# Pairwise products of two batch rows in one matmul, and eleven tables looked up by one-hot matmul in every group but the first

**Profile.** How to read it: one execution, slowest core, us unless ns; L and a number is a source line. 1 busy time by engine, 2 the same in 40 slices (tenths; PEclk the granted TensorE clock), 3 DMA queues, 4 the chain that set the end, 5 groups by cost and what they waited for, 6 DMA issues and landing times.

```text
span 389.3 us, 15034 instructions
## 1 busy us (share of the span) xinstructions
PE 350.9 (90%) x6304; PEld 325.7 (84%) x6304; DVE 272.2 (70%) x1041; ACT 228.1 (59%) x494; POOL 276.6 (71%) x285
## 2 busy tenths in 40 slices
PE   0857759999799999999999999999999999999498
PEld 0856649998699979998889989998899989998377
DVE  2999986993479937894669927894679837972631
ACT  2468274755538555774847565764758465853623
POOL 4878777777777777777777777777777777772230
PEclk9999999999899999999999999999999999999779
DMA  7977253344222532225222532225222421221000
GB/s 260 382 225 232 79 165 80 84 137 102 56 77 59 161 89 63 73 60 153 54 79 61 166 85 71 57 66 145 57 80 62 146 59 50 59 58 30 6 13 2
DMA packets 20491, 38.39 MB, mean 99 GB/s; under 512 B 7048, under 2 KB 9288, under 8 KB 20424
## 3 DMA queue, kind: packets, MB, share of 16 engines
q0 software_dynamic: 8864, 17.37, 17.2%
q1 hardware_dynamic: 9472, 17.14, 13.7%
q10 hardware_dynamic: 2088, 2.92, 2.3%
HBM read 36.53 MB, written 0.01 MB: 94 GB/s over the span
## 4 chain that ended last, share of the span: by engine, by line
PE 68%; POOL 19%; issue 7%; DVE 3%; DMA 2%; ACTq 1%; ACT 0%; DVEq 0%
POOL rows L431 19%; PE fill_ps L470 18%; PE fill_ps L471 18%; PE pair_ps L486 10%; PE mlp_ps L498 8%; PE fill_ps L453 6%; PE mlp_ps L518 5%; DVE work L370 3%; ACTq L332 1%; DMA ids_sb<-ids_d 1%; PE mlp_ps L535 1%; PE fill_ps L509 1%; DMA rows<-tbl_d,ids_sb 1%; PE fill_ps L527 0%; PE mlp_ps L527 0%
## 5 line engine op out<-in xcount | busy, mean ns | idle before, releaser
L431 POOL DMA_INDIRECT rows<-tbl_d,ids_sb x264 | 269.2, 1020 | 83.4 <-issue 79.5
L723 DVE TENSOR_SCALAR one_hot<-hot_ids 128x256 fp32r<-128x256 f32 x760 | 185.5, 307 | 33.4 <-PE fill_ps L471 22.0
L470 PE MATMUL fill_ps<-one_hot,table_hi 128*128 128x256 f32 x760 | 191.1, 291 | 16.4 <-DVE one_hot L723 16.3
L471 PE MATMUL fill_ps<-one_hot,table_lo 128*128 128x256 f32 x760 | 186.4, 285 | 0.0
L470 PEld LDWEIGHTS fill_ps<-one_hot,table_hi 128*128 128x128 f32 x760 | 147.5, 194 | 18.0 <-issue 15.6
L471 PEld LDWEIGHTS fill_ps<-one_hot,table_lo 128*128 128x128 f32 x760 | 147.7, 194 | 0.2
L370 ACT COPY work<-pair_ps 26x112 f32<-26x112 f32 (+1 forms) x300 | 71.2, 237 | 60.4 <-PE pair_ps L486 57.2
L370 DVE COPY work<-pair_ps 26x112 f32<-26x112 f32 x212 | 54.9, 259 | 61.4 <-PE pair_ps L486 58.8
L598 ACT COPY et<-fill_ps 128x512 f32<-128x512 f32 (+1 forms) x72 | 76.4, 1193 | 3.1 <-PE fill_ps L453 2.8
L610 ACT COPY et<-fill_ps 128x512 f32<-128x512 f32 (+1 forms) x44 | 50.1, 1183 | 41.5 <-PE fill_ps L471 39.4
L486 PEld LDWEIGHTS pair_ps<-et 128*26 128x26 f32 x4096 | 45.3, 105 | 22.9 <-issue 14.7
(11 more groups left out here) (32 smaller groups left out, 62.5 us busy)
## 6 DMA issues: line engine op xcount, KB each, us to landing
hot_ids<-ids_hot_d SPq DMA_DIRECT2D x34, 256.0 KB, 3.7
rows<-tbl_d,ids_sb POOLq DMA_INDIRECT x264, 3.0
work<-tbl_d SPq DMA_DIRECT2D x5, 640.0 KB, 4.2
work<-tbl_d SPq DMA_DIRECT2D x4, 512.0 KB, 7.4
hot_ids<-ids_hot_d ACTq DMA_DIRECT2D x6, 256.0 KB, 7.8
w_sb<-w_d ACTq DMA_DIRECT2D x5, 256.0 KB
w_sb<-tbl_d SPq DMA_DIRECT2D x1, 640.0 KB, 3.9
w_sb<-tbl_d SPq DMA_DIRECT2D x1, 512.0 KB, 12.1
```

The source lines that it names most:

```text
L431: nc.gpsimd.indirect_dma_start(out=rows[:, t, c, :], out_offset=None, in_=tables[f], in_offset=bass.IndirectOffsetOnAxis(ap=ids_sb[:, tile ...
L470: nc.tensor.matmul(to, table_hi[:, CHUNK_AT[k] + c, :], hot, start=(c == 0), stop=False)
L471: last = nc.tensor.matmul(to, table_lo[:, CHUNK_AT[k] + c, :], hot, start=False, stop=(c == CHUNKS_OF[k] - 1))
L723: last = nc.vector.tensor_scalar(one_hot[:, (first + c - c0) % ONE_HOT_RING, :], ids, float(c), None, ALU.is_equal)
```

**Old kernel.**

| what | before |
|---|---|
| median of three runs | 391.4 us |
| the profiled execution | 391.13 us |
| its span | 389.3 us |
| TensorE (PE) busy | 350.9 us (90%) |
| VectorE (DVE) busy | 272.2 us (70%) |
| ScalarE (ACT) busy | 228.1 us (59%) |
| GpSimd (POOL) busy | 276.6 us (71%) |
| TensorE busy from 100 to 360 us | 98% |
| TensorE waits for a one-hot of VectorE (L723) | 16.3 us |
| TensorE waits for gathered rows | 7.1 us |
| weight load of the pairs, 26 columns, mean of one | 105 ns |
| weight load of the look-ups, 128 columns, mean of one | 194 ns |

**Task.**

```python
e = stack([tbl_f[ids[:, f]] for f in range(27)], axis=1)     # 2048 x 27 x 128
x = einsum('bfd,bgd->bfg', e, e)
z = x[:, TRIL_I, TRIL_J]                                     # 351 pairs below the diagonal
h = concatenate([z, dense_ctx], axis=1)                      # 367
h = maximum(h @ W_top1 + b_top1, 0)                          # 512
h = maximum(h @ W_top2 + b_top2, 0)                          # 256
y = h @ W_top3                                               # 1
# tables: 1,000 or 1,250 rows (17 small), 12,500 (9), 125,000 (1)
```

**Modification.** Two neighbouring batch rows are now the operands of one matmul. Each row of `et` is padded from 27 to 32 features (the padding is zeroed once), so that the weights are 58 columns (26 of one row, 6 that are not used, 26 of the next) and the moving side is 52 columns. The products of a row with itself are the diagonal blocks; the blocks between the two rows are not used. A matmul writes 58 of 64 output partitions, so two stand side by side instead of four, and a step of 64 rows has 32 matmuls instead of 64. Its products fill two banks instead of one, so both banks belong to one step, and a step waits until all earlier products are moved; the last step of the last group uses two banks of the fills instead. VectorE and ScalarE now take two strips each in every step (before, ScalarE had all four of step 2). Groups 1, 3 and 5 look up eleven tables instead of ten; the first group keeps ten. The ring of id buffers has five slots instead of six.

```diff
-N_HOT = [10, 10, 11, 10, 11, 10, 11, 11]
+N_HOT = [10] + [11] * 7
...
+ROWS_A_BANK = BANK_ROWS // 2
...
-IDS_RING = 6
+IDS_RING = 5
...
     if g == LAST:
-        shares = {"dve": (STRIPS, STRIPS, 0, STRIPS - 1), "act": (0, 0, STRIPS, 1)}
+        shares = {"dve": (STRIPS, STRIPS - 1, 2, 2), "act": (0, 1, 2, 2)}
     else:
-        shares = {"dve": (2, 2, 0, 2), "act": (2, 2, STRIPS, 2)}
+        shares = {"dve": (2, 2, 2, 2), "act": (2, 2, 2, 2)}
...
-        et = sb("et", [P, COLS, FEATURES])
+        et = sb("et", [P, COLS, STRIP])
...
+        def pair_psum(g, bank):
+
+            return fill_all[:, 2:4, :] if (g, bank) == (LAST, PAIR_BANKS - 1) else pair_ps[:, :, :]
...
             for s in strips:
-                frm = pair_ps[bank % 2][STRIP * s:STRIP * s + PAIR_COLS, 0:BANK_ROWS * PAIR_COLS].rearrange(
-                    "p (r g) -> p g r", r=BANK_ROWS)
-                at = bank // TILE_BANKS * P + s * STRIP + bank % TILE_BANKS * BANK_ROWS
+                frm = pair_psum(g, bank)[STRIP * s:STRIP * s + PAIR_COLS, :, 0:BANK_ROWS * PAIR_COLS].rearrange(
+                    "p b (r t g) -> p t g b r", t=2, g=PAIR_COLS)[:, s % 2]
+                at = bank // TILE_BANKS * P + s // 2 * 2 * STRIP + bank % TILE_BANKS * STRIP + s % 2
                 for q in range(STRIPS):
-                    last = copy(pair_cols[STRIP * q:STRIP * q + PAIR_COLS, place(q + 1)[1]:, at:at + BANK_ROWS],
-                                frm[:, q::STRIPS, :])
+                    last = copy(pair_cols[STRIP * q:STRIP * q + PAIR_COLS, place(q + 1)[1]:, at:at + STRIP - 1:2].rearrange(
+                        "p g (b r) -> p g b r", b=2), frm[:, q::STRIPS, :, :])
...
-                wait_moved(pe, BANK[step] - 1)
+                wait_moved(pe, BANK[step] - (1 if (g, bank) == (LAST, PAIR_BANKS - 1) else 0))
+                if (g, bank) == (LAST, PAIR_BANKS - 1):
+                    pe.wait_ge(fill_moved, len(FILL))
                 for r in range(BANK_ROWS):
-                    for s in range(STRIPS):
-                        row = t * P + s * STRIP + bank % TILE_BANKS * BANK_ROWS + r
-                        last = nc.tensor.matmul(
-                            pair_ps[bank % 2][32 * s:32 * s + PAIR_COLS, r * PAIR_COLS:(r + 1) * PAIR_COLS],
-                            et[:, row, 0:FEATURES - 1], et[:, row, 1:FEATURES], start=True, stop=True)
+                    for half in range(2):
+
+                        row = t * P + 2 * half * STRIP + bank % TILE_BANKS * STRIP + 2 * r
+                        to = pair_psum(g, bank)[2 * STRIP * half:2 * STRIP * half + STRIP + PAIR_COLS, r // ROWS_A_BANK,
+                                                r % ROWS_A_BANK * 2 * PAIR_COLS:(r % ROWS_A_BANK + 1) * 2 * PAIR_COLS]
+                        two = et[:, row:row + 2, :].rearrange("p r f -> p (r f)")[:, 0:STRIP + PAIR_COLS]
+                        last = nc.tensor.matmul(to, two, et[:, row:row + 2, 1:FEATURES], start=True, stop=True)
                 last.then_inc(pair_full, 1)
...
         def _(dve):
+            nc.vector.memset(et[:, :, FEATURES:].rearrange("p r f -> p f r"), 0.0).then_inc(pad_ok, 1)
```

More of the change, by code:

```diff
@@ L265, in build @@
         b1_sb, b2_sb, w3_sb = vectors[:, 0:K2], vectors[:, K2:K2 + M2], vectors[:, K2 + M2:K2 + 2 * M2]
-        y_row = sb("y_row", [1, COLS])
-        work = sb("work", [P, max(SLOTS + K2 + M2, (RAW_SLOTS - 1) * MAX_CHUNKS * DIM // COLS), COLS])
+        work = sb("work", [P, max(SLOTS + K2 + M2 + 1, (RAW_SLOTS - 1) * MAX_CHUNKS * DIM // COLS), COLS])
         pair_cols = work[:, 0:SLOTS, :]
@@ L272, in build @@
         work_flat = work[:, :, :].rearrange("p a b -> p (a b)")
+        y_row = work[0:1, SLOTS + K2 + M2, :]
         raw = [work_flat[:, s * MAX_CHUNKS * DIM:(s + 1) * MAX_CHUNKS * DIM] for s in range(RAW_SLOTS - 1)]
         raw.append(w1_sb[:, :, :].rearrange("p a b -> p (a b)"))
-        fill_ps = [ctx.enter_context(nc.psum_tensor(f"fill_ps{i}", [P, 512], F32)) for i in range(FILL_RING)]
-        pair_ps = [ctx.enter_context(nc.psum_tensor(f"pair_ps{i}", [P, 512], F32)) for i in range(2)]
+        fill_all = ctx.enter_context(nc.psum_tensor("fill_ps", [P, FILL_RING, 512], F32))
+        fill_ps = [fill_all[:, i, :] for i in range(FILL_RING)]
+        pair_ps = ctx.enter_context(nc.psum_tensor("pair_ps", [P, 2, 512], F32))
         mlp_ps = [ctx.enter_context(nc.psum_tensor(f"mlp_ps{i}", [P, 512], F32)) for i in range(2)]
         y_ps = [mlp_ps[0][STRIP * t:STRIP * t + 1, COLS:COLS + P] for t in range(GROUP_TILES)]
-        y_last_ps = [pair_ps[t][0:1, 0:P] for t in range(GROUP_TILES)]
+        y_last_ps = [pair_ps[0:1, t, 0:P] for t in range(GROUP_TILES)]
         first_ids_in = sem("first_ids_in")
@@ L292, in build @@
         ident_ok = sem("ident_ok")
+        pad_ok = sem("pad_ok")
         first_row_ok = sem("first_row_ok")
@@ L547, in _ @@
             pe.wait_ge(ident_ok, 2)
+            pe.wait_ge(pad_ok, 1)
             for step in STEPS:
```

**Effect.** The kernel now needs 2.7% more time.

The changed kernel takes 401.88 us (median of nine runs, 400.49 to 403.06) against 391.08 us for the kernel before in ten runs: ratio 1.027, 95% interval 1.0247 to 1.0293. It is 10.8 us slower. The forecast was 387.5 us.

A forecast was written before the change was run, and what follows sets the result against it. GpSimd's gathers were taken to bound the kernel up to 98.9 us, TensorE from there on. Terms -2.6 + 4.3 - 8.4 + 1.4 = -5.3 us gave 386.1 us, shaded to 387.5 us, range 381 to 397.

The forecast's parts named there:

- The saving of 0.3 us a step: Steps of pairs on TensorE: half the instructions, 1.77 to 1.47 us, for 28 steps behind 98.9 us: -8.4 us.
- The rival: Steps of pairs: weight loads set them, 52 ns for 58 columns, 1.7 us as before, program 394 us; chance of slower 0.28.
- Waits for both banks, +1.4 us: Steps of pairs wait until the one before is moved out; moves just fit, 0.2 us on each of seven groups.
- VectorE has room for it: VectorE's moves of products: two strips more per group, about 2 us, which it has room for; no cost in the sum.
- The tables: Look-ups, one more hot table: groups 3 and 5 +4.8 us less 0.5 for transposes; group 1 -2.6 us, fewer gathers.

The follow-up runs named there:

- the wait alone: Kernel before with its own shares, each step of pairs waiting until all earlier steps are moved out, save the last of all: 403.31 us against 388.6 us, ratio 1.0343.

**Why the prediction was wrong.**

The forecast was 387.5 us (381 to 397), faster by about 1%. Measured: 401.88 us, 2.7% slower.

**Main cause.** One matmul for two rows is no faster than the two matmuls that it replaces: a step of pairs takes 1.85 us, where it took 1.77 us. So nothing pays for what comes with it, the waits for both banks, VectorE's larger share of the moves, and three more tables. With the pairs in their new form and the old tables the kernel took 397.45 us, 6.5 us more than before (ratio 1.0169, 1.0115 to 1.0223). With the old matmuls, and only the new waits and the new shares of the strips, it took 398.43 us, 8.9 us more (1.0245, 1.0168 to 1.0323). The eleventh table alone took 393.37 us, 2.4 us more (1.0075, 1.0042 to 1.0108). The whole is 10.8 us; pairs and tables alone add up to 8.9 us, and the rest is within the intervals or the effect of one on the other, which the runs don't part. In the profiled executions (span 400.8 us against 389.3 us) the five groups in the middle lose 8.8 us: 4.8 us to the tables, about 2 us to late one-hot matrices, 1.5 us to the steps of pairs, the rest to the layers; the part behind loses 2.4 us, where the steps of pairs of the last group and their waits take 3.1 us more.

**The saving of 0.3 us a step: the step that failed.** The prediction divided the streaming of 52 columns in two passes (43 ns) by two places and took 1.39 us as the new limit, on the ground that the old step was held up by instructions or weight loads and the change would free it of both. The streaming was sized about right: with 34 weight columns instead of 58, instructions at one place (one of the groups of output partitions that work side by side) started every 45.8 ns. But it isn't the limit. With half the moving columns the changed step stayed at 1.82 us, and with half the moving columns and 34 weight columns it fell to 1.18 us. Weight loads set it: at one place an instruction with 58 weight columns starts every 53.3 ns. Halving the number of instructions also halved the places, and each load got longer. The old instructions (two a matmul), at four places, started every 8.3 ns, so the four for two rows took 33.3 ns; the merged ones start every 26.7 ns, so the two for two rows take 53.3 ns. Without a break an old step took 1.20 us; it took 1.77 us on average because of breaks of 0.2 to 0.3 us, one to three a step, whose cause is open. The change ended the breaks, and the longer loads took more than that. A term of -8.4 us was really about +2 us (0.075 us for each of 28 steps; 20 steps in the middle: +1.5 us). The Trainium skill, page "TensorE: Matmul & The Clock Gate", section "LDWEIGHTS (loading the stationary operand)", says that a load's time goes with its columns and not with the contraction rows, columns / 1.2 in ns. By the page's figure 58, 34 and 26 columns would be an estimated 48, 28 and 22 ns. The trace agrees on the slope: with two places and 26 moving columns, instructions at one place start every 53.3, 33.3 and 26.7 ns, 5 ns above each.

**The rival had the mechanism.** "Weight loads set the step" was named as the way to the other side, with 52 ns for 58 columns (53.3 ns measured at one place), 1.7 us for the step and 394 us for the program. The chip showed 1.85 us, and the rival's time was short by 8 us because the two terms below were small in it too. Its "as before" was luck: the old step was as long for another reason, its breaks.

**"Waits for both banks, +1.4 us": too small, and in the wrong place.** In the middle groups the moves did just fit, as read from the trace before: no wait of a step for moved products is seen there. But in the last group two steps waited 3.12 and 2.83 us, and in the first group one waited 3.21 us; in all 9.2 us against 0.5 us. Behind two of these waits TensorE was granted the lower of its two clock levels (1.2 GHz) for most of the step: the one at 54.45 us took 3.38 us, and that at 377.56 us took 2.96 us. That isn't a cost of the change alone, since the last group of the kernel before had the lower level, too (granted clock 0.50 from 364.1 to 374.3 us). Part is paid back, since 4.9 us of stalls within steps of pairs and 7.1 us of waits for gathered rows are gone.

**"VectorE has room for it": false.** Its share of the span is 70%, but it makes one-hot matrices only one look-up ahead, and it waits for each step of pairs in between. The number that mattered was its time to spare, 22.0 us of waiting for used-up one-hot matrices in the whole run. With the shares changed alone it was 5.9 us, and the kernel took 393.75 us (1.0117, 1.0048 to 1.0185). In the changed kernel it is 2.5 us. There look-ups grow by 6.7 us in five groups, of which the two more tables are 4.8 us; the other 2 us or so are VectorE's lateness.

**The tables: right in size.** A table's ten chunks took 2.40 us (a look-up of 60 matmuls 7.27 us, of 40 matmuls 4.87 us), as forecast, twice in the middle. The wait for rows in group 1 (2.4 us) was gone with the two gathers less; one of 4.2 us in the first group stayed. Alone this part cost 2.4 us, where the forecast was -2.6 + 4.3 = +1.7 us.

**What to carry to other kernels.**

Before merging small matmuls, read from single starts how long one instruction holds its place and how many places work side by side; the mean of a step hides breaks, here a third of its time. At the same two places two rows took 53.3 ns merged or not, and the merged step was shorter only by its breaks (1.85 us against 1.95 us); at four places, unmerged, they took 33.3 ns. So a merge that gives up places has to win back more than that. Price the buffers too: a result that fills both banks gives up the double buffer, and the wait comes where the order of steps has nothing to put between. Read an engine's room from how long it waits for its consumer, not from its busy share.

**What the runs showed of the hardware.**

- Float32 matmuls (two instructions each) with 26 weight and 26 moving columns start every 6.7 to 8.3 ns at four places side by side and every 13.3 ns at two. At one place that is 26.7 ns in both at first, and 33.3 ns later in a step with four. With two places the time at one goes with the weight columns: 26.7 ns at 26, 33.3 ns at 34, 53.3 ns at 58. The Trainium skill, page "TensorE: Matmul & The Clock Gate", section "Back-to-back issue gap", gives about 60 cycles (25 ns) for up to 64 moving columns. The 26.7 ns at one place is near that, but with places side by side instructions started every 6.7 to 16.7 ns, and for those the measurement decides.
- At 58 weight columns 26 or 52 moving columns made no difference (53.3 ns); at 34 weight columns they did (33.3 and 45.8 ns).
- After idle times of 3.21 and 2.83 us TensorE's granted clock was 0.50 in one step of pairs (the lower of its two levels, 1.2 GHz) and 0.54 on average in another, and at 0.50 a step took 3.38 us instead of 1.84 us. The step at 372.23 us, behind an idle time of 3.12 us, still took 1.85 us. The windows of these two slow steps in the changed kernel (the clock is the third number from the end):

```profile
54.50:57.80 3.30, 3.30 (x64) 3.23 (x64) 0.00 (x0) 0.00 (x0) 2.50 (x3) 0.50 0.35 93
377.60:380.50 2.90, 2.90 (x64) 2.90 (x66) 0.00 (x0) 0.00 (x0) 2.74 (x6) 0.54 0.06 11
```

- Steps with 128 short instructions show breaks that no engine ends: idle time of 4.9 us in the kernel before and 9.0 us with the wait alone, and shorter ones that only the starts show (1.20 us for a step without a break, 1.77 us on average). In the changed kernel, with 64 a step, there is no such idle time. The cause wasn't tried.
